# Value projection of the halos in column groups, joined ends of the probability strips, and a projection that runs tile by tile

## What was changed

The 16 halo tokens are multiplied in two items, each for two blocks of output features: four column groups of the array take two halves of the contraction for two blocks, into rows 0, 32, 64 and 96 of one bank. ScalarE copies the second halves out and VectorE adds them to the first, into a new tile Vt. Vt holds, per pair of heads and pair of query tiles, the 16 end rows of V in four row groups of 32, and GpSimd copies the other ends there from VTOK; the first Q/K matmul waits for all of them. The 16 end columns of the four strips of a step now stand side by side and are transposed at once, so a step has five transposes and three value matmuls with one for all ends; the two small copies into ptail put them in the matching rows. The rings of tstrip and pstrip have three and two slots in place of four and four; the masks are stored once for two heads. The tail's lead is six groups, (tile 0: blocks 0, 1), (tile 1: 0, 1), (tile 0: 2, 3), and the rest follows tile by tile; FFN tile 0 starts in slot 8 in place of 6. The layernorm always writes ymid, the ring of abuf has three slots. Of the memsets at the start, those of KTz and pstrip come later and that of VTOK's ninth tile is replaced by Vt's.

```diff
@@ -22,19 +22,22 @@
 KG = 347
-SW = NT * 2 * KWIN
+SW = NT * KWIN
+PSTEP = 5 * 128
 NEG = -1.0e30
 EPS = 1e-5
 SEQ = 8192
 NB = 512
 HALFW = 8 * NB
 FULLW = 16 * NB
-VROW = 9 * 128
+VROW = 8 * 128
+V_ITEMS = ([(0, vt) for vt in range(8)] + [(0, 8)] + [(1, vt) for vt in range(8)]
+           + [(2, vt) for vt in range(8)] + [(2, 8)] + [(3, vt) for vt in range(8)])
 STEPS = 64
 LAG_S = 3
 LAG_T = LAG_S + 3
 QUERIES = 2 * KWIN
-LEAD = 3
+LEAD = 1
 FFN0 = 1 + NT - LEAD
...
@@ -108,27 +111,30 @@
...
-    KTz = place("KTz", 4 * TOK, BF16, at_f + 24576)
-    pstrip = place("pstrip", 16 * 256, BF16, at_f + 32896)
...
-    tstrip = place("tstrip", 16 * KWIN, F32, at_f + 45184)
-    ptbuf = place("ptbuf", 8 * KWIN, BF16, at_f + 54400)
...
+    Vt = place("Vt", 16 * 4 * 128, BF16, at_f + 24576)
+    KTz = place("KTz", 4 * TOK, BF16, at_f + 40960)
+    pstrip = place("pstrip", 2 * PSTEP, BF16, at_f + 49280)
+    vhal = place("vhal", NB, F32, at_f + 60032, rows=64)
...
+    tstrip = place("tstrip", 12 * KWIN, F32, at_f + 55936)
+    ptbuf = place("ptbuf", 8 * 128, BF16, at_f + 62848)
+    ptail = place("ptail", 2 * 64, BF16, at_f + 64896)
...
-    ymid = place("ymid", D, F32, at_f)
+    ymid = place("ymid", D, F32, at_f + 49152)
...
-    abuf = place("abuf", 4 * D, F32, at_f + 24576)
+    abuf = place("abuf", 3 * D, F32, at_f + 24576)
...
...
@@ -184,13 +194,23 @@
-    def v_rows(vt):
-        return 128 if vt < 8 else 2 * HALO
     def v_evac(n):
-        ng, vt = divmod(n, 9)
-        return (VTOK4[0:v_rows(vt), 4 * ng:4 * ng + 4, vt, :],
-                vbanks[n % 4][0:v_rows(vt), :].rearrange("p (h c) -> p h c", c=128))
+        ng, vt = V_ITEMS[n]
+        return (VTOK4[:, 4 * ng:4 * ng + 4, vt, :], vbanks[n % 4][:].rearrange("p (h c) -> p h c", c=128))
+    def v_end(ng, b, h2):
+        p0 = 32 * (2 * (b % 2) + h2)
+        return Vt4[p0:p0 + 16, 4 * ng:4 * ng + 4, b // 2, 64 * h2:64 * h2 + 64]
+    def v_by_dve(n):
+        return V_ITEMS[n][1] == 8 or n % 2 == 0
+    def v_evacuated(n):
+        count = len([i for i in range(n + 1) if v_by_dve(i) == v_by_dve(n)])
+        return (v_evv if v_by_dve(n) else v_evs), count
@@ -232,16 +252,29 @@
     def ts(g):
-        return tstrip[:, (g % 4) * 4 * KWIN:(g % 4 + 1) * 4 * KWIN]
+        return tstrip[:, (g % 3) * 4 * KWIN:(g % 3 + 1) * 4 * KWIN]
     def ts3(g):
         return ts(g).rearrange("p (u c) -> p u c", c=KWIN)
     def pu(g):
-        return pstrip[:, (g % 4) * 1024:(g % 4 + 1) * 1024].rearrange("p (u c) -> p u c", c=256)
+        return pstrip[:, (g % 2) * PSTEP:(g % 2) * PSTEP + 512].rearrange("p (u c) -> p u c", c=128)
+    def p_ends(g):
+        return pstrip[:, (g % 2) * PSTEP + 512:(g % 2 + 1) * PSTEP]
     def pt(g):
-        return ptbuf[:, (g % 2) * 4 * KWIN:(g % 2 + 1) * 4 * KWIN].rearrange("p (u c) -> p u c", c=KWIN)
+        return ptbuf[:, (g % 2) * 512:(g % 2 + 1) * 512]
+    def pt_end(g, i):
+        return ptail[64 * i:64 * i + 64, (g % 2) * 64 + 32 * i:(g % 2) * 64 + 32 * i + 32].rearrange(
+            "p (h c) -> p h c", c=16)
+    def window(mask_, g, i):
+        b = 2 * (g % 4) + i
+        return mask_[:, b * KWIN:(b + 1) * KWIN][:, None, :].broadcast_to([128, 2, KWIN])
@@ -279,8 +312,8 @@
-    lead = [("p", t_, ng) for ng in range(4) for t_ in range(LEAD)]
-    rest = [("p", t_, ng) for t_ in range(LEAD, NT) for ng in range(4)]
+    lead = [("p", t_, ng) for t_, ng in ((0, 0), (0, 1), (1, 0), (1, 1), (0, 2), (0, 3))]
+    rest = [("p", t_, ng) for t_ in range(LEAD, NT) for ng in range(4) if ("p", t_, ng) not in lead]
     ffn = [("f", t_, ng) for t_ in range(NT) for ng in range(4)]
@@ -331,7 +364,7 @@
     def at(t_):
-        return abuf[:, (t_ % 4) * D:(t_ % 4 + 1) * D]
+        return abuf[:, (t_ % 3) * D:(t_ % 3 + 1) * D]
...
@@ -431,16 +463,26 @@
             load_v(2, 1, 0, FULLW)
-            g_.wait_ge(tile_mm, 9)
-            load_v(3, 2, 0, FULLW)
-            load_strip(0)
-            load_strip(1)
-            g_.wait_ge(tile_mm, 18)
-            load_v(4, 3, 0, FULLW)
-            load_strip(2)
-            load_strip(3)
-            load_proj(0)
-            load_proj(1)
+            g_.wait_ge(vt_clear, 1)
+            for n in range(len(V_ITEMS)):
+                if n == 9:
+                    g_.wait_ge(tile_mm, 9)
+                    load_v(3, 2, 0, FULLW)
+                    load_strip(0)
+                    load_strip(1)
+                if n == 17:
+                    g_.wait_ge(tile_mm, 17)
+                    load_v(4, 3, 0, FULLW)
+                    load_strip(2)
+                    load_strip(3)
+                    load_proj(0)
+                    load_proj(1)
+                ng, vt = V_ITEMS[n]
+                if 1 <= vt < 8:
+                    g_.wait_ge(*v_evacuated(n))
+                    for h2 in range(2):
+                        g_.tensor_copy(v_end(ng, vt - 1, h2), VTOK4[0:16, 4 * ng:4 * ng + 4, vt, 64 * h2:64 * h2 + 64]
+                                       ).then_inc(vt_made, 1)
             g_.wait_ge(mask_in[1], 16)
@@ -455,10 +497,12 @@
                     g_.wait_ge(recip, r_ + 1)
-                    if r_ >= 4:
-                        g_.wait_ge(p_tr, r_ - 3)
-                    g_.tensor_mul(pu(r_)[:, :, 0:KWIN], ts3(r_),
-                                  rtotal(r_)[:, :, None].broadcast_to([128, 4, KWIN])).then_inc(normed, 1)
+                    if r_ >= 2:
+                        g_.wait_ge(p_tr, r_ - 1)
+                    g_.tensor_mul(p_ends(r_).rearrange("p (u c) -> p u c", c=32)[:, :, 0:16], ts3(r_)[:, :, 128:KWIN],
+                                  rtotal(r_)[:, :, None].broadcast_to([128, 4, 16]))
+                    g_.tensor_mul(pu(r_), ts3(r_)[:, :, 0:128],
+                                  rtotal(r_)[:, :, None].broadcast_to([128, 4, 128])).then_inc(normed, 1)
                 if step(g):
@@ -495,25 +539,42 @@
+            def v_bank_free(n):
+                if n >= 4:
+                    t.wait_ge(*v_evacuated(n - 4))
             def v_tile(n, k0, k1):
-                ng, vt = divmod(n, 9)
-                rows = v_rows(vt)
+                ng, vt = V_ITEMS[n]
                 if k0 == 0:
                     if vt == 0:
                         t.wait_ge(vw_in[0 if ng == 0 else ng + 1], 16)
                     t.wait_ge(tx_v, min(vt + 1, 8) + 1)
                     t.wait_ge(tx_s, min(vt + 1, 8) + 1)
-                    if n >= 4:
-                        t.wait_ge(v_evv if n % 2 == 0 else v_evs, (n - 4) // 2 + 1)
+                    v_bank_free(n)
                 elif n == 0:
                     t.wait_ge(vw_in[1], 16)
                 for kc in range(k0, k1):
-                    last = t.matmul(vbanks[n % 4][0:rows, :],
-                                    lnT[:, kc * TOK + 128 * vt:kc * TOK + 128 * vt + rows],
+                    last = t.matmul(vbanks[n % 4][:], lnT[:, kc * TOK + 128 * vt:kc * TOK + 128 * vt + 128],
                                     vwbf[:, (ng % 2) * FULLW + kc * NB:(ng % 2) * FULLW + (kc + 1) * NB],
                                     start=(kc == 0), stop=(kc == 15))
                 if k1 == 16:
                     last.then_inc(tile_mm, 1)
+            def v_halos(n):
+                ng = V_ITEMS[n][0]
+                t.wait_ge(vw_in[ng + 2], 16)
+                t.wait_ge(tx_v, 9)
+                t.wait_ge(tx_s, 9)
+                v_bank_free(n)
+                for k8 in range(8):
+                    for q in range(4):
+                        kc = q // 2 * 8 + k8
+                        last = t.matmul(vbanks[n % 4][32 * q:32 * q + 2 * HALO, :],
+                                        lnT[:, kc * TOK + OWN:kc * TOK + OWN + 2 * HALO],
+                                        vwbf[:, (q % 2) * FULLW + kc * NB:(q % 2) * FULLW + (kc + 1) * NB],
+                                        start=(k8 == 0), stop=(k8 == 7))
+                last.then_inc(tile_mm, 1)
...
@@ -556,8 +617,8 @@
                 for u in range(4):
-                    t.transpose(tbank[:, u * 256:u * 256 + 128], pu(g)[:, u, 0:128], ident[:])
-                    last = t.transpose(tbank[:, u * 256 + 128:u * 256 + 256], pu(g)[:, u, 128:256], rolled[:])
+                    t.transpose(tbank[:, u * 128:u * 128 + 128], pu(g)[:, u, :], ident[:])
+                last = t.transpose(tbank[:, 512:640], p_ends(g), rolled[:])
                 last.then_inc(p_tr, 1)
@@ -567,11 +628,10 @@
                 for i in range(2):
-                    b = 2 * (g % 4) + i
-                    o = obank[:, i * 256:i * 256 + 256]
-                    t.matmul(o, VTOK4[:, ph, b, :], pt(g)[:, 2 * i:2 * i + 2, 0:128], start=True, stop=False)
-                    last = t.matmul(o.rearrange("p (h c) -> p h c", c=128)[:, :, 112:128], VTOK4[:, ph, b + 1, :],
-                                    pt(g)[:, 2 * i:2 * i + 2, 128:KWIN], start=False, stop=True)
+                    t.matmul(obank[:, i * 256:i * 256 + 256], VTOK4[:, ph, 2 * (g % 4) + i, :],
```

(148 more changed lines are left out.)

1 line of the change is left out of this document (removed).

## The computation

```python
def attn(x, qkv_w, proj_w, proj_b):
    qkv = (x @ qkv_w.T).reshape(Bb, Nn, 3, H, hd).transpose(2, 0, 3, 1, 4)
    q, k, v = (qkv[0], qkv[1], qkv[2])
    attn = jnp.einsum('bhnd,bhmd->bhnm', q, k) * scale
    m = _local_mask(WINDOW, Nn)      # (8 - |i-j|/2)/8 where i-8 <= j < i+8, else 0
    attn = jnp.where(m != 0.0, attn * m, -jnp.inf)
    attn = jax.nn.softmax(attn, axis=-1)
    out = jnp.einsum('bhnm,bhmd->bhnd', attn, v)
    return out.transpose(0, 2, 1, 3).reshape(Bb, Nn, C) @ proj_w.T + proj_b

def ffn(x, weight, gamma, beta, ln_weight, ln_bias):
    xn = (x - mean) * rsqrt(var + EPS) * ln_weight + ln_bias
    out = jnp.einsum('bsk,ok->bso', xn, jnp.sign(weight))
    return out * jnp.max(jnp.abs(weight)) * gamma + beta

x = x + _layernorm(attn(_layernorm(x), ...))
x = x + _layernorm(ffn(_layernorm(x), ...))
```

## Baseline

| what | us |
|---|---|
| time before, median of 3 (lowest, highest) | 713.51 (712.29, 714.14) |
| the profiled execution, its span on the slowest core | 712.51, 710.7 |
| busy: TensorE, VectorE, ScalarE, GpSimd | 657.1, 425.3, 331.4, 205.5 |
| VectorE's memsets before the first statistics end | at 14.1 |
| last V matmul, first Q/K matmul | at 166.8 |
| Wp, blocks 2 and 3, issued | at 447.6 and 448.2 |
| Wp, blocks 2 and 3, landed behind the issue | 19.3 and 32.3 |
| last FFN matmul group done | at about 695 |

### Profiler output for the unedited kernel

How to read it: one execution, slowest core, us unless ns; L and a number is a source line. 1 busy time by engine, 2 the same in 40 slices (tenths; PEclk the granted TensorE clock), 3 DMA queues, 4 the chain that set the end, 5 groups by cost and what they waited for, 6 DMA issues and landing times.

```text
span 710.7 us, 13294 instructions; the slowest of 8 cores (707.4 to 710.7 us)
## 1 busy us (share of the span) xinstructions
PE 657.1 (92%) x4048; PEld 355.1 (50%) x4048; DVE 425.3 (60%) x798; ACT 331.4 (47%) x888; POOL 205.5 (29%) x271
## 2 busy tenths in 40 slices
PE   0599999999999999999999999899999999879992
PEld 0344444444666666666666666544444544434441
DVE  7795101011567777777777777521588848787764
ACT  0223000001467777777777777712343324545343
POOL 2000000000566666666666665700000100000000
PEclk9999999999999999999999999999999999999997
DMA  8994939940335565555555653792546495735453
GB/s 195 285 226 129 190 59 156 173 86 1 60 61 97 116 117 124 117 120 120 121 117 119 119 121 92 118 177 92 141 114 190 140 276 177 236 107 190 133 191 149
DMA packets 18101, 98.66 MB, mean 139 GB/s; under 512 B 2274, under 2 KB 2274, under 8 KB 11490
## 3 DMA queue, kind: packets, MB, share of 16 engines
q0 software_dynamic: 10656, 67.11, 44.1%
q1 hardware_dynamic: 7378, 30.71, 15.0%
HBM read 114.59 MB, written 16.78 MB: 185 GB/s over the span
## 4 chain that ended last, share of the span: by engine, by line
PE 73%; DVE 10%; issue 9%; DMA 3%; ACT 3%; POOL 1%; DVEq 0%; ACTq 0%; SPq 0%; POOLq 0%
PE bank L535 31%; PE bank L598 18%; PE bank L511 15%; DVE bnst L799 3%; PE bank L551 2%; PE bank L559 2%; PE bank L560 2%; PE bank L572 2%; DMA bet<-bias_bc 2%; DVE ymid L945 1%; DMA y_scratch<-abuf 1%; ACT junk L788 1%; DMA fwstage<-ffn_wt 1%; ACT tstrip L725 1%; PE bank L658 1%
## 5 line engine op out<-in xcount | busy, mean ns | idle before, releaser
L535 PE MATMUL bank<-lnT,wbf 128*128 128x512 bf16 (+2 forms) x1280 | 248.4, 338 | 0.0
L535 PEld LDWEIGHTS bank<-lnT,wbf 128*128 128x128 bf16 x1280 | 122.7, 98 | 83.8 <-issue 0.4
L424 POOL TENSOR_TENSOR tstrip<-tstrip,maskb 128x288 f32<-128x288 f32 x128 | 93.5, 731 | 158.5 <-DVE tstrip L822 158.5
L511 PE MATMUL bank<-vwbf,lnT 128*128 128x512 bf16 (+1 forms) x576 | 128.8, 382 | 5.2 <-ACT lnT L667 5.2
L725 ACT ACTIVATE tstrip<-tstrip,soft 128x144 f32<-128x144 f32 x256 | 103.5, 405 | 44.4 <-DVE soft L881 44.1
L598 PE MATMUL bank<-Wf,attnT 128*128 128x512 fp8e4 x512 | 114.5, 387 | 0.0
L598 PE MATMUL bank<-Wp,attnT 128*128 128x512 bf16 x512 | 113.3, 379 | 0.5 <-DVE attnT L876 0.5
L822 DVE TENSOR_TENSOR tstrip<-bank,maskm 128x288 f32<-128x288 f32 x128 | 58.0, 453 | 64.1 <-PE bank L551 63.9
L511 PEld LDWEIGHTS bank<-vwbf,lnT 128*128 128x128 bf16 (+1 forms) x576 | 54.9, 97 | 75.4 <-issue 12.4
L598 PEld LDWEIGHTS bank<-Wf,attnT 128*128 128x128 bf16 x512 | 50.9, 100 | 61.8 <-issue 4.2
L598 PEld LDWEIGHTS bank<-Wp,attnT 128*128 128x128 bf16 x512 | 49.6, 98 | 58.1 <-issue 1.0
(11 more groups left out here) (101 smaller groups left out, 694.4 us busy)
## 6 DMA issues: line engine op xcount, KB each, us to landing
fwstage<-ffn_wt SPq DMA_DIRECT2D x32, 512.0 KB, 5.4
wbf<-qk_strips POOLq DMA_DIRECT2D x32, 512.0 KB, 6.7
xbuf<-x_shard POOLq DMA_DIRECT2D x8, 1024.0 KB, 13.6
Wp<-proj_wt POOLq DMA_DIRECT2D x4, 2048.0 KB, 33.0
xre<-x_shard POOLq DMA_DIRECT2D x8, 1024.0 KB, 9.2
y_scratch<-abuf POOLq DMA_DIRECT2D x8, 1024.0 KB, 6.5
ybuf<-y_scratch SPq DMA_DIRECT2D x8, 1024.0 KB, 8.6
out<-fbuf POOLq DMA_DIRECT2D x7, 1024.0 KB, 10.6
```

Of the source, the lines that this page charges most:

```text
L424: g_.tensor_add(ts(g)[:, i * QUERIES:(i + 1) * QUERIES], ts(g)[:, i * QUERIES:(i + 1) * QUERIES], maskb[:, b * QUERIES:(b + 1) * QUERIES]) ...
L511: last = t.matmul(vbanks[n % 4][0:rows, :], lnT[:, kc * TOK + 128 * vt:kc * TOK + 128 * vt + rows], vwbf[:, (ng % 2) * FULLW + kc * NB:(ng ...
L535: last = t.matmul(qkbanks[gg % 3][:, 0:wd], wslot(2 * ph + is_k)[:, kc * 128:(kc + 1) * 128], lnT[:, kc * TOK + c0:kc * TOK + c0 + wd], st ...
```

## Forecast, written ahead of the run

TensorE was taken to bound the kernel almost throughout. Halos -9.5, transposes -10.7, start -2, the wait for V's ends +1.7 and tail 0 summed to -20.5 us, so 693 us; predicted 692.5 us, range 683 to 701.

## On the chip

The kernel now needs 2.5% less time.

The kernel takes 694.77 us (median; lowest 694.56) against 713.33 before, a ratio of 0.975 with a 95% interval of 0.9721 to 0.9779. The slowest core's span falls from 710.7 to 692.8 us. Of its five executions one stood apart at 722.46 us, with one die slowed, and is left out of the ratio; the other four took 694.56, 694.6, 694.94 and 697.72 us.

The account below looks back on a forecast made before the run.

Parts of the forecast that it names:

- Halos: V of the halos on TensorE: 64 matmuls in four side-by-side column groups take 4 to 5.5 us, not 14.5; 9.5 us off.
- Transposes: Attention steps on TensorE: eight transposes become five, at 0.056 us each over 64 steps, saving 10.7 us.
- ScalarE's 128 small copies: Attention steps: ACT, at 202 of 284 us, gets two more small copies per step, expected to stay just below TensorE.
- Start: Before the first statistics: 8,192 columns cleared instead of 10,304, so 2 us earlier, as TensorE waits for VectorE there.
- The wait for the last end rows of V before the first Q/K matmul: Before attention: the first Q/K waits for the last end of V on GpSimd, +1.7 us.
- Tail: Projection and FFN after attention: about 9 us gained beside the FFN, against +7 and +2 us at its head; net 0.
- the wait beside the FFN: Between 600 and 640 us: TensorE's 7.6 us idle at clock 0.91 mostly goes with two layernorm tiles left there, about 9 us.
- the wait for the last block of projection weights: Head of the tail: weights landing at 480.5 us are needed at about 473, as sixth group instead of tenth: +7 us.
- that for the layernorm of tile 0: Head of the tail: the layernorm of tile 0 has five groups of cover, +2 us.
- The sum: Whole kernel: all terms together give -20.5 us, so 693 us.
- The way it might have ended slower: Serial column groups, 0.25 us waits per attention step (16 us), 10 us weight stall: 719 us; slower given 0.04.

## Review

### Why the prediction was right

The forecast was 692.5 us in a range of 683 to 701; measured were 694.77. The main cause of the gain is that two pieces of work left TensorE's stream, which is busy almost without a break from the V matmuls up to the tail: the V matmuls of the halos pass in 3.8 us in place of 14.5, and three of eight transposes per attention step are gone. Giving each back alone costs 11.3 us (all halo matmuls in one column group, 706.05 us) and 10.4 us (three more transposes a step, 705.2 us).

- **Halos, forecast -9.5 us.** Right, slightly low. In one group an item of 32 matmuls takes 7.07 us; in four it takes 1.90, so four groups are 3.7 times as fast, and the two items save 10.3 us. The forecast left 4 to 5.5 us for the 64 matmuls, with room for weight loads; they take 3.8, so the loads are hidden. The Trainium skill, "TensorE: Matmul & The Clock Gate", Part 3 (packing small matmuls), says that outputs in distinct 32-partition column groups run concurrently, and this trace agrees: the four matmuls of a round, one in each group, start within 11 ns. It gives 2.38 times for three groups; the 3.7 for four is this case's own.
- **Transposes, forecast -10.7 us.** Right: with three transposes a step given back alone the kernel took 10.4 us more. The time from the first Q/K to the first projection matmul fell by 11.1 us, from 280.66 to 269.55; the transposes are 9.9 of it. The sum had no term for the rest, about 1.2 us: a step also has three value matmuls in place of four. ScalarE's 128 small copies were feared as a new limit; they run 0.179 us each, and ScalarE stays at 209 of 270 us while TensorE is busy for 269.85.
- **Start, forecast -2 us.** Too much: -0.8. The memsets end 2.2 us earlier (11.9 against 14.1 us), but then VectorE waits 1.42 us for the halo rows of x. The step that failed is that less clearing would move the first statistics by its full length: the load of x was next in line.
- **The wait for the last end rows of V before the first Q/K matmul, forecast +1.7 us.** 2.00 measured.
- **Tail, forecast 0 net.** Right: with the old order of the tail put back alone the kernel took 694.18 us, which is no measurable difference. Waits at one end of the tail were traded for waits at the other. On the slowest core the wait beside the FFN of about 9 us is gone, the wait for the last block of projection weights is 6.2 us (forecast 7), and that for the layernorm of tile 0 is 5.4 (forecast 2). The forecast of the last one missed that a strip of FFN weights is loaded in the middle of VectorE's program order between tile 0's statistics and its layernorm, and holds VectorE for 5.0 us on that core and for 2.6 to 3.2 on the others. With that strip moved one slot on the kernel took 692.63 us, 2.1 less, with overlapping intervals. The sum also priced waits alone, and stretches at a lower clock follow them: the 64 projection matmuls behind the 5.4 us wait took 16.03 us in place of 13.98.
- **The sum.** Between the slowest cores it is -17.9 us: -0.8 for the start, -8.9 from there to the first Q/K matmul (about -10.9 for the halos, +2.0 for the new wait), -11.1 in the attention, +3.5 up to the last matmul and -0.6 behind it; forecast were -20.5. The halos and the attention gained 1.8 us more than forecast, the start and the new wait 1.5 less; the missing 2.6 us stand in the tail. They are not the new order's own price, since the kernel with the old order ends no earlier. What grew is the spread between cores, from 3.3 us (707.4 to 710.7) to 7.5 (685.3 to 692.8): in the profiled executions the medians of the two dies fell by 20.7 and 19.9 us, about the forecast, and the slowest core, which makes the time, by 17.9. No term of the forecast stood for that; why the cores spread is only shown as far as their waits differ (4.3 to 7.6 us for the last weights, 3.0 to 5.4 for tile 0).
- **The way it might have ended slower** needed column groups that run one after the other, a step bound by the ring of two probability slots, and a 10 us stall for the weights. The first two did not come (1.90 us an item; no wait in the steps before the tail), and the stall was 6.2 us.

The two waits at the head of the tail are one chain and not two prices. With two groups of other work put ahead of the last block of projection weights, its wait fell from 6.2 to 0.7 us, tile 0's grew from 5.4 to 12.6, and the time stayed at 694.92 us: tile 0's last group can't be done before about 465 us, and the layernorm starts from there.

What stays open: of the 11.3 us lost with all halo matmuls in one column group and the 7.2 lost with the groups one after another, the items on TensorE explain 10.3 and 5.2. The rest is not more than the cores and executions of one kernel differ by (694.56 to 697.72 us for the changed one), and no cause for it was shown.

### What to carry to other kernels

Where TensorE is full, count what leaves its stream and price it by the run of back-to-back instructions it stood in: 9.5 us forecast against 10.3 and 10.7 against 10.4 came of that here. Count every instruction that changes, also the small ones: one value matmul less in a step stands for about 1.2 us that the sum did not have. Matmuls with few columns of weights (16 here) are cheap when their neighbours in the stream stand in different column groups; interleave the groups in the innermost loop. A reordering that only shifts who waits for whom is worth its sum of waits, and filling one hole does nothing if the chain behind it starts at a landing that has not moved: look for the chain's own stops first. Where the time is that of the slowest of eight cores, look at all of them: a stage that waits for a landing can be faster on the median core and no faster on the slowest.

### What the runs showed of the hardware

The order of issue across column groups has an intermediate state: interleaved 1.90 us an item, eight in a row per group 4.51, all in one group 7.07. All three are rounds of 0.216 us: 8 rounds of four matmuls, 20 rounds (four of one, twelve of two, four of one), and 32 of one. With eight in a row the 20 rounds come out if the first four matmuls of a group run beside the last four of the group before. The trace does not name the groups, so this assignment is inferred from the counts, and other lengths of run were not tested.

The switch to column groups and back costs next to nothing: eight rounds of 0.216 us are 1.73 us, the item takes 1.83 from its first matmul to the next ordinary one. The Trainium skill, "TensorEngine Tiling (Array Packing)", Tiling Modes (key properties), says that changing the tiling mode drains the engine; whether it does can't be told from this trace, but at most 0.1 us an item is left for it.

The granted clock, which has the levels 2.4 GHz (1.0) and 1.2 GHz (0.5), was 0.85 on average in the window that holds the 5.4 us wait (482 to 505 us on core 4):

```profile
487.63 1.86 PE L723 MATMUL bank<-identb,xnb 128*128 128x128 bf16 x16 [5.40 <-DVE xnb L1027]
489.28 16.03 PE L658 MATMUL bank<-Wp,attnT 128*128 128x512 bf16 x64
505.15 1.06 PE L723 MATMUL bank<-identb,xnb 128*128 128x128 bf16 x16
506.04 13.98 PE L658 MATMUL bank<-Wp,attnT 128*128 128x512 bf16 x64
```

The same work right behind the wait took 0.8 and 2.05 us more. Behind the 6.2 us wait 96 Wp matmuls took 22.18 us, some 1.3 more than at 0.216 us each. So 11.6 us of waiting were followed by about 4 us of slower work. It was not so behind each wait: core 0 waited 3.0 us at the same place, its 16 transposes took 1.05 us and its granted clock in that window was 1.00. Nor does all of the 5.5 us by which the Wp matmuls are busier on core 4 stand behind these two waits: before either of them, at 432.22 us, five Wp matmuls took 2.34 us in place of 1.24, with a granted clock of 0.92 from 427 to 448 us on this core and 1.00 on cores 0, 1 and 3.
